# The rows of maxima are laid into the q stack by ScalarE's DMA queue

**Profile.** How to read it: one execution, slowest core, us unless ns; L and a number is a source line. 1 busy time by engine, 2 the same in 40 slices (tenths; PEclk the granted TensorE clock), 3 DMA queues, 4 the chain that set the end, 5 groups by cost and what they waited for, 6 DMA issues and landing times.

```text
span 686.8 us, 17040 instructions
## 1 busy us (share of the span) xinstructions
PE 527.7 (77%) x4293; PEld 345.8 (50%) x4326; DVE 447.8 (65%) x1402; ACT 379.9 (55%) x915; POOL 365.5 (53%) x577
## 2 busy tenths in 40 slices
PE   2168599799898897998895997722299999999940
PEld 0034255345354354454452453321199999999930
DVE  4267476668669668778675676154267777777726
ACT  4326477686685775876673677511055555555520
POOL 7113244554884875875875575754334454544444
PEclk9999899999999999999998899855589999999975
DMA  3425235145145244253286130533412222222228
GB/s 75 110 89 133 72 86 131 35 124 139 39 122 148 61 118 119 63 133 99 79 223 170 41 86 18 185 138 107 102 46 67 60 59 67 60 58 66 58 86 281
DMA packets 61937, 67.79 MB, mean 99 GB/s; under 512 B 8402, under 2 KB 52245, under 8 KB 59456
## 3 DMA queue, kind: packets, MB, share of 16 engines
q1 hardware_dynamic: 56128, 58.22, 31.1%
q0 software_dynamic: 4608, 8.47, 3.9%
q10 hardware_dynamic: 1152, 0.53, 0.4%
HBM read 44.63 MB, written 21.12 MB: 96 GB/s over the span
## 4 chain that ended last, share of the span: by engine, by line
PE 39%; DMA 19%; issue 13%; DVE 12%; POOL 8%; ACT 5%; SPq 1%; DVEq 1%; POOLq 1%; ACTq 0%
DMA result_rows<-yg,ydest 8%; PE pO L844 8%; PE pU L874 7%; DMA qs<-nmT 7%; PE pS L860 6%; PE pU L992 4%; PE pS L1002 4%; PE pU L878 3%; PE pM L832 2%; POOL pr L596 2%; POOL routed_rows L643 2%; PE pM L922 2%; ACT yg L790 1%; ACT z L686 1%; PE pM L947 1%
## 5 line engine op out<-in xcount | busy, mean ns | idle before, releaser
L700 ACT ACTIVATE pr<-pS 128x512 f32<-128x512 f32 (+1 forms) x352 | 188.9, 559 | 100.3 <-PE pS L860 73.4
L874 PE MATMUL pU<-ks,qs 96*128 96x512 bf16 (+3 forms) x512 | 120.2, 316 | 22.7 <-DMA ks<-k_parts 17.8
L656 POOL DMA_INDIRECT result_rows<-yg,ydest x80 | 78.8, 985 | 95.9 <-ACT yg L790 80.8
L844 PE MATMUL pO<-pr,va 128*9 128x512 f32 (+3 forms) x1024 | 96.9, 452 | 37.9 <-DMA qs<-nmT 22.5
L1063 DVE TENSOR_REDUCE nmax<-pU 128x2 f32<-128x1024 f32 x64 | 78.4, 1225 | 71.9 <-PE pU L878 70.4
L596 POOL TENSOR_SCALAR_AFFINE_SELECT pr<-pr 128x512 f32<-128x512 f32 x128 | 81.1, 638 | 64.6 <-ACT pr L700 61.3
L860 PE MATMUL pS<-qs,ks 128*128 128x256 bf16 (+3 forms) x480 | 109.3, 301 | 7.2 <-ACT pr L700 6.4
L643 POOL DMA_INDIRECT routed_rows<-rows,dest x64 | 65.5, 1024 | 55.8 <-DVE res_row L1181 36.0
L1002 PE MATMUL pS<-qs,xnT 128*128 x640 | 87.3, 280 | 0.3 <-issue 0.2
L874 PEld LDWEIGHTS pU<-ks,qs 96*128 96x128 bf16 x512 | 46.7, 101 | 80.8 <-issue 32.4
L860 PEld LDWEIGHTS pS<-qs,ks 128*128 128x128 bf16 x512 | 45.9, 99 | 76.0 <-ACT pr L700 33.1
(11 more groups left out here) (168 smaller groups left out, 852.1 us busy)
## 6 DMA issues: line engine op xcount, KB each, us to landing
ks<-k_parts SPq DMA_DIRECT2D x48, 192.0 KB
qs<-q_parts SPq DMA_DIRECT2D x16, 384.0 KB
xg<-routed_rows SPq DMA_DIRECT2D x80, 65.0 KB, 1.8
w1s<-L_ffn_W SPq DMA_DIRECT2D x4, 1024.0 KB, 6.9
ks<-result_rows SPq DMA_DIRECT2D x8, 512.0 KB, 7.0
q_parts<-parts SPq DMA_DIRECT2D x16, 192.0 KB, 2.8
k_parts<-parts SPq DMA_DIRECT2D x16, 192.0 KB, 2.7
qs<-q_parts SPq DMA_DIRECT2D x16, 192.0 KB
```

Of the source, the lines that this page charges most:

```text
L656: pool.indirect_dma_start(results[:, :], bass.IndirectOffsetOnAxis(ap=ydest[q][:, 0:1], axis=0), yg[q % 2][:, :], None, bounds_check=2 * B ...
L700: act.activation(prob_of[kb][:, h:h + nh, :], pS[:, (g + i) % 2, 0:nh * QN[kb]].rearrange("p (h q) -> p h q", h=nh), ACT.Exp, scale=SCALE) ...
L844: last = pe.matmul(pO[32 * h:32 * h + HD + 1, kb * P:T], va[pvp][:, kb, G * gm + h, :], prob_of[kb][:, h, :], start=(kb == 0), stop=(kb == ...
L874: pe.matmul(dst, qs[0:MROW, p1, h, qt * P:(qt + 1) * P], ks[0:MROW, p1, h, 0:(qt + 1) * P], start=start, stop=False, skip_group_check=True)
```

**Old kernel.**

| what | value |
|---|---|
| time, median of 3 runs | 686.7 us |
| profiled execution, its own time | 688.54 us |
| its span in the profile | 686.8 us |
| TensorE, VectorE, ScalarE, GpSimd busy | 77%, 65%, 55%, 53% of the span |
| granted TensorE clock, mean | 0.915 |
| from 160 to 210 us: TensorE, ScalarE busy | 44.82 us, 35.81 us |
| DMA of the maxima (qs<-nmT) | 32 issues of 12 KB, by SyncE |
| one of them: issue at SyncE, min, median, max | 698, 764, 847 ns |
| from one sample's first such issue to the next sample's | 106.92 to 154.47 us |
| stack loads of a sample half | q parts 384 and 192 KB, k parts 3 x 192 KB |

**Computes.**

```python
def attention(t):                       # 8 x 512 x 128
    q, k, v = split(t @ w_qkv)          # 16 heads of 8
    scores = (q @ k.T) / sqrt(8)        # causal, the rest masked
    out = softmax(scores) @ v
    return layernorm(out @ w_proj + b_proj + t) * gamma + beta

def experts(t):                         # 16 banks, top 2
    probs = softmax(t @ Wr + br)
    gate = the two largest probs, the others 0
    y = relu(t @ W1[e] + b1[e]) @ W2[e] + b2[e]
    return sum over e of gate[e] * y[e]

x = x + attention(layernorm(x))
x = x + experts(layernorm(x))
```

**Patch.** SyncE's step M is taken out. ScalarE's step M issues the same DMA right after its own copy into nmT, with a wait for that copy in between. Sizes, source, target and semaphores of the transfer are as before.

```diff
@@ SyncE
-                    elif name == "M":
-                        n1 = 4 * b + (g - 1 + LEAD)
-                        q, gm = (g - 1) % 2, (g - 1 + LEAD) % G
-                        pq = (pb + (g - 1 + LEAD) // G) % 2
-                        sp.wait_ge(s_nmT, held(sp, n1 + 1))
-                        if not isinstance(b, int) or n1 >= 2:
-                            sp.wait_ge(s_mr[q], held(sp, 8 * (n1 - q)))
-                        sp.dma_start(qs[MROW:MROW + 3, pq, G * gm:G * gm + G, :], nmT[q][:, :]).then_inc(s_mr[q], 16)
@@ ScalarE
                         act.wait_ge(s_mr[q], due(8 * (n1 - q)))
                         act.copy(nmT[q][:, :], pMb[0:3 * G * NT, 0:P]).then_inc(s_nmT, 1)
+                        gm, pq = (g - 1 + LEAD) % G, (pb + (g - 1 + LEAD) // G) % 2
+                        act.wait_ge(s_nmT, n1 + 1)
+                        act.dma_start(qs[MROW:MROW + 3, pq, G * gm:G * gm + G, :], nmT[q][:, :]).then_inc(s_mr[q], 16)
```

**Effect.** The edit saved 0.58% of the run time.

The changed kernel takes 683.43 us (median of 20 runs, 678.73 to 686.97) against 687.25 us for the kernel before (20 runs on the same chips). The ratio is 0.9942 with a 95% interval of 0.9918 to 0.9967: 0.6%, some 4 us, faster. The forecast was 670 us.

A forecast was written before the change was run, and what follows sets the result against it. It took nearly full TensorE, stalled for the maxima, to bound attention: 23 us won, less 10 us for ScalarE's issues partly hidden in idle time, leaves some 17 us, so 670 us, range 654 to 687 us.

The forecast's parts named there:

- The rows get a queue that holds nothing else, so they land in 2 to 3 us: Attention's rows of maxima: in a queue without the large stack copies they land in 2 to 3 us, not 7.51 us.
- The stack copies start up to 2 us earlier: SyncE's queue: no longer waiting for the maxima, SyncE starts the k-stack copies up to 2 us earlier.
- 39 us in eight waits: TensorE's stall for the maxima, once per sample: 22.5 us ahead of PV products plus 16.5 us ahead of score weights.
- 23 us less 10 us: Whole kernel: 23 us won over the samples, less 10 us for ScalarE partly hidden in idle time; some 17 us claimed.
- at 95% busy: A sample of 47.5 us with 42.5 us of TensorE work would last 44.7 us, 2.8 us less.
- 0.3 us of each issue felt, about 10 us: ScalarE's 32 issues among the exponentials: two score banks leave 0.3 us of each felt, about 10 us.
- The other side: DMA engines still serve the maxima behind large copies: 39 us stay, 16 us added, about 702 us; slower by over 1% 0.13.

**Why the prediction was right in direction and wrong in size.**

The main cause of the small gain: ScalarE's 32 issues, each 0.73 us in the middle of the exponentials, give back some 10 us, and a queue of its own does not bring the maxima in ahead of the stack copies. TensorE waits 13.1 us less for the maxima and 11.6 us more for exponentials. With the issue on ScalarE added alone, to an idle buffer, the kernel took 696.16 us against 686.53 us; from there to the changed kernel the ratio falls from 1.0139 to 0.9942, 13.5 us of 686.5 with an uncertainty of some 5 us. What shortened the stall was, as far as the runs tell, SyncE's shorter program, and the queue only in the last sample.

1. "The rows get a queue that holds nothing else, so they land in 2 to 3 us." This is the step that failed. Each sample has four slots, g = 0 to 3; SyncE's stack loads for the next sample are issued after the maxima of g = 0 and before those of g = 1, and it is those of g = 1 that come late. In the changed kernel they landed in 3.83 to 10.50 us. In the kernel that issued the same rows from both engines at once, ScalarE's landed in 7.58, 7.69, 7.59, 6.89 and 7.32 us and SyncE's in 7.76, 7.70, 7.58, 6.88 and 7.32 us. Behind the stack loads the small transfer landed late whichever queue held it. In most samples of both kernels, before and after, it landed 0.6 to 0.9 us after the end of the last 8 KB packet of those loads.

   The Trainium skill, in "DMA: Bandwidth & Descriptors", section "Queues, rings and completion order", says that each DMA engine takes turns between its queue rows, packet by packet. The landings of the pairs alone neither show nor exclude it, but the packets of the same execution show turns: from 124.50 to 125.07 us six packets of ScalarE's queue, of 256 bytes, went three every 0.4 us, each followed within 0.02 us by an 8 KB packet of SyncE's queue. By that, turns are no fast lane here. The 12 KB are 48 packets, on three engines as it seems, so 16 on each; if each lets one 8 KB packet of about 0.4 us go ahead, that is up to some 6 us (an estimate from these packets and durations). What turns do not explain is the start: ScalarE's first packet moved 5.05 us after its issue, against 1.37 us where no stack loads are under way. That stays open.

   "Trainium Kernel Development and Optimization", section "Key Constraints", also of the Trainium skill, says that DMAs of all issuing engines run on the same 16 DMA engines and interleave, and that issuing from several saves only the sequencer's time; that agrees with these five pairs. In the last sample the own queue did help: there SyncE's queue also held a 1 MB weight load ahead of the maxima, and ScalarE's landed 2.5 us before SyncE's.

2. "The stack copies start up to 2 us earlier." Named in passing and given no place in the sum, this goes with most of the shorter stall. SyncE no longer issues the maxima nor waits for them, and its loads of samples 1 to 5 were issued 0.8 to 3.2 us sooner against ScalarE's copy of the maxima in slot g = 0. In one sample the maxima were issued at 166.19 us before and 166.27 us after, the last load 3.0 us sooner, and the maxima landed 3.0 us sooner; in another the loads were 2.3 us sooner and the landing was no better (7.20 against 7.09 us).

   Counted alike, up to the landing of late maxima, TensorE stood 23.3 us before, 19.3 us with ScalarE's issue added to an idle buffer, 10.7 us with SyncE's issue taken out but its wait kept, and 10.3 us in the changed kernel. From the second to the third the time fell 1.3%, 9.1 us, and the standing 8.6 us; there SyncE is spared the 0.77 us of issue ahead of the loads, and the second transfer is gone too, which were not separated. From the third to the fourth, which takes SyncE's wait out, the ratio fell from 1.0007 (0.9976 to 1.0039) to 0.9942 (0.9918 to 0.9967), 4.5 us, and the standing 0.4 us. So sooner loads without the wait do not show as less waiting for maxima, and what the 4.5 us are stays open: a kernel that also lacks the wait, with the second half of the loads one place on, took 0.999 of before (0.9946 to 1.0033).

3. "39 us in eight waits" was mis-sized: it adds the waits of the matmuls (22.5 us) to those of the weight loads (16.5 us). The timeline before has both for one stall:

```profile
78.53 0.11 PEld L860 LDWEIGHTS pS<-qs,ks 128*128 128x128 bf16 x1 [5.97 <-DMA qs<-nmT]
79.07 1.47 PE L844 MATMUL pO<-pr,va 128*9 128x384 f32 x8 [6.34 <-DMA qs<-nmT]
```

All three waits of the weight loads lie inside waits of the matmuls. The sum behind it was loose as well: 23 us less 10 us are 13 us and not 17, and a sample "at 95% busy" was a guess. The matmuls' 22.5 us in five waits, with two more gaps of 2.11 and 1.99 us that end as the maxima land and that the view puts down to something else, make 26.6 us in seven stalls, one in each of seven samples and not in eight (23.3 us of it up to the landings). That the stall was worth having was right: with SyncE still issuing, and half of the loads moved behind the maxima, the waits fell to 1.6 us and the kernel took 668.61 us, 17.9 us less. That is the 670 us of the forecast, by another road and by luck.

4. "0.3 us of each issue felt, about 10 us" was right within the noise. The idle copies cost 0.30 us each, net, give or take 0.15; two kernels that differ in who issues, with the loads spread out in both (682.47 and 668.61 us), lay 13.9 us apart, and without the longer wait in the last sample that is 0.17 to 0.28 us an issue. In the changed kernel and in the four others with an issue on ScalarE, TensorE's matmuls wait 17.1 or 17.2 us for exponentials, against 4.0 and 5.5 us where SyncE alone issues.

5. The other side, "the DMA engines serve the small transfer behind the large ones even from another queue: 702 us", was right that the maxima stay behind the stack loads, and wrong in the time, because it kept the whole stall. Neither the sooner loads were counted nor the slots that ScalarE's issue stretches in the first two samples (the slot ahead of the late maxima of sample 1 lasted 11.20 instead of 10.31 us); both give the loads more time to finish before the maxima are needed.

The sum by waits: 11.6 us more for exponentials, 13.1 us less for maxima, 1.5 us less in all, in one profiled execution of each. In these two executions the attention part was 1.2 us longer after the change and the rest 3.5 us shorter, which no wait named here explains, and the granted clock was a little higher after (0.928 against 0.915). So where the 4 us between the medians come from can't be placed.

**What to carry to other kernels.**

Before a small transfer is moved to another queue, see which data was issued ahead of it and when: if it lands just after the last packet of a large copy, try first to issue that copy in two parts or later; here that gave 17.9 us and the other queue 4 us. An issue inside the program of an engine that others wait for has a price, here about 0.3 us of the 0.73 us that the profile shows for it; and a step taken out of a program also takes away the wait that paced what stood behind it. A transfer of many small packets that takes turns with large ones pays for a large one each time. Waits of the matmuls and of the weight loads are two views of the same stall and are not added.

**What the runs showed that was not expected.**

Two queues of one core took turns, and the small transfer in the emptier queue was hardly faster for it: in six of seven pairs, issued within 0.2 us of each other behind stack loads, the two landed within 0.2 us of each other. ScalarE's first packet moved up to 3.5 us ahead of SyncE's, and then its packets of 256 bytes alternated with SyncE's of 8 KB. The queue mattered in one pair, where a 1 MB load lay ahead in SyncE's: 10.57 us in ScalarE's queue, 13.03 us in SyncE's.

The maxima run on few DMA engines. The queue rows of the page, before and after:

```profile
q10 hardware_dynamic: 1152, 0.53, 0.4%
```

```profile
q10 hardware_dynamic: 2784, 0.93, 0.6%
```

The 32 transfers brought 1632 packets into ScalarE's queue, 51 each, and the copy has 48 rows: 3 packets more, of 4 bytes each. The Trainium skill, in "DMA: Bandwidth & Descriptors", section "Why a DMA increments its semaphore by 16 and not by 1", says that each engine that a transfer uses adds one increment of its own, and that their number divides the outer sizes of both sides (here 48 rows and 3 rows); the 3 extra packets agree with three engines. Whether sixteen would have landed sooner was not tried.

A stall of TensorE can be paid a second time in its clock. Windows of the kernel before around the stall at 122 us (busy us of PE, PEld, DVE, ACT and POOL, granted clock, DMA share, GB/s):

```profile
110.00:122.00 12.00, 11.85 (x108) 6.37 (x106) 8.78 (x15) 7.68 (x16) 5.52 (x11) 1.00 0.67 165
122.00:126.00 4.00, 1.06 (x13) 0.33 (x11) 1.84 (x9) 1.19 (x2) 2.78 (x8) 1.00 0.21 67
126.20:129.40 3.20, 3.20 (x13) 1.39 (x11) 1.92 (x5) 1.19 (x2) 0.24 (x1) 0.50 0.02 5
```

TensorE is 11.85 of 12 us busy at the full clock (2.4 GHz), stands for 2.94 us, and just after that its granted clock is 0.50, the lower of its two levels (1.2 GHz). The clock fell so during, or within 1 us behind, five of the seven stalls of that execution (6.34, 2.94, 2.11, 2.69 and 8.10 us); in the 4 us behind the other two (2.40 and 1.99 us) it stayed at 1.00. How much of the 17.9 us of the best run is clock was not taken apart.
